# A decoder layer: how the q parts pass through DRAM, the order of the first loads, and where the context spectra are made

### What is the reference?

```python
def _L0_attn_ref(x, Wk, Wv, Wq, Wp, bp):      # 8 heads of 16 share one k and one v
    k = x @ Wk
    v = x @ Wv
    q = jnp.einsum('btc,qcd->bqtd', x, Wq)
    wei = jnp.einsum('bqtd,bsd->bqts', q, k) * scale
    wei = jnp.where(causal, wei, -jnp.inf)
    wei = jax.nn.softmax(wei, axis=-1)
    out = jnp.einsum('bqts,bsd->btqd', wei, v).reshape(b, t, -1)
    return out @ Wp + bp

def _L0_xattn_ref(queries, keys, values, ...):
    q = (queries @ Wq + bq).reshape(B, Lq, H, DK)
    k = (keys @ Wk + bk).reshape(B, Lk, H, DK)   # Lk = 77, padded with zeros to 512
    v = (values @ Wv + bv).reshape(B, Lk, H, DK)
    ...
    qf = jnp.fft.rfft(qt)
    kf = jnp.fft.rfft(kt)
    c = qf.real * kf.real + 1j * -(qf.imag * kf.imag)
    corr = jnp.fft.irfft(c, n=Lq).astype(qt.dtype)
    agg = _time_delay_agg_inference(vt, corr)    # softmax of the 12 best delays, shifted sums of v
    out = jnp.transpose(agg, (0, 3, 1, 2)).reshape(B, Lq, H * DK)
    return out @ Wo + bo

x = _layernorm(x + _L0_attn_ref(x, ...), axis=-1)
x = _layernorm(x + _L0_xattn_ref(x, ctx_1024, ctx_1024, ...), axis=-1)
x = _layernorm(x + _L0_ffn_ref(x, w_gate, w_up, w_down), axis=-1)   # a quantised gated FFN
```

### Which lines change?

Each of the three q parts of a batch is written to DRAM once, and the read repeats it with a stride of zero, where before the write repeated it. The first load of x is waited for before the context weights are issued; x of batch 1, the first 128 rows of the DFT table and the row bias are issued behind the bounce of batch 0; q and k of batch 1 are projected between the first max units, and `max_rows` 0 is sent in the midst of the bounce of batch 1. The context's k is made transposed for all batches at once (`ctx_kT`) and multiplied by Wq at the start (`ctx_kq`); in the slots of batch 0 `ctx_z` alone remains, four matmuls against the DFT table. The row sums of k that went with the spectrum's first column are taken by VectorE. Twelve instead of eight warm-up matmuls stand ahead of the max units, and one more ahead of 15 of the first 18 max units. The diff, cut to its core:

```diff
-PE_ONCE = {5: [("ctx_kf", 0)], 7: [("ctx_z", 0)], 8: [("ctx_kf", 1)], 10: [("ctx_z", 1)], 18: [("ctx_kf", 2)],
-           20: [("ctx_z", 2)], 21: [("ctx_kf", 3)], 23: [("ctx_z", 3)],
-           86: [("w_turn", 0)], 87: [("w_turn", 1)], 88: [("w_turn", 2)]}
+PE_ONCE = {7: [("ctx_z", 0)], 10: [("ctx_z", 1)], 20: [("ctx_z", 2)], 23: [("ctx_z", 3)], 86: [("w_turn", 0)], 87: [("w_turn", 1)], 88: [("w_turn", 2)]}
...
-FIRST_JOBS = [("q", 0), ("k", 0), ("v", 0), ("ctx_k",), ("ctx_vT",), ("ctx_vo",), ("q", 1), ("k", 1)]
-START_JOBS = FIRST_JOBS + [("max_rows", 0)]
+FIRST_JOBS = [("q", 0), ("k", 0), ("ctx_kT",), ("ctx_vT",), ("v", 0), ("ctx_vo",), ("ctx_kq",)]
+BESIDE = {(0, 3): ("q", 1), (0, 7): ("k", 1), (1, 1): ("max_rows", 0)}
+START_JOBS = FIRST_JOBS + list(BESIDE.values())
...
-                r, k = Q_PART.index(n), Q_PART.count(n)
-                a, d = qpart[b % 2][n][:, :], qdram[b, r]
-                sp.dma_start(bass.AP(tensor=d.tensor, offset=d.offset, ap=[[T, P], [P * T, k], [1, T]]),
-                             bass.AP(tensor=a.tensor, offset=a.offset, ap=[a.ap[0], [0, k], [1, T]]))\
-                    .then_inc(q_in_dram[n], 16)
+                sp.dma_start(qdram[b, n], qpart[b % 2][n][:, :]).then_inc(q_in_dram[n], 16)
...
-                sp.dma_start(qstack[b % 3][D * r:D * (r + k), :, :], qdram[b, r:r + k].rearrange("r d h q -> (r d) h q"))\
+                d = qdram[b, n]
+                sp.dma_start(qstack[b % 3][D * r:D * (r + k), :, :],
+                             bass.AP(tensor=d.tensor, offset=d.offset, ap=[[0, k], [NH * T, D], [1, NH * T]]))\
                     .then_inc(q_landed[b % 3], 16)
...
             sp.dma_start(xT[:, 0, :], xT_in[:, 0:T]).then_inc(s_x[0], 16)
+            sp.wait_ge(s_x[0], 16)
             sp.dma_start(weights[:, :, :].rearrange("p w c -> p (w c)"), weights_in).then_inc(s_cw, 16)
             sp.dma_start(ctxT[:, :, :], ctxT_in).then_inc(s_cw, 16)
             sp.dma_start(col_bias[:, :], col_bias_in).then_inc(s_cw, 16)
+            bounce(0)
+            sp.dma_start(xT[:, 1, :], xT_in[:, T:2 * T]).then_inc(s_x[1], 16)
+            sp.dma_start(dft[:, 0, :], dft_in[0:P, :]).then_inc(s_dft0, 16)
             load_bias()
-            sp.dma_start(xT[:, 1, :], xT_in[:, T:2 * T]).then_inc(s_x[1], 16)
-            bounce(0)
-            bounce(1)
-            max_rows(0)
+            bounce(1, 0)
             max_rows(1)
...
+                elif kind == "ctx_kT":
                     landed(act, job)
-                    if b >= 2:
-                        act.wait_ge(misc_filled, ORDER[("ctx_z", b - 2)] + 1)
-                    s.activation(kf0[:, b, 0:1], src[:, 0:1], ACT.Copy)
-                    s.activation(kfT[b % 2][:, :], src, ACT.Copy).then_inc(freed(job), 1)
+                    act.wait_ge(s_cw, 48)
+                    s.activation(ckT[:, :, :], src[:, 0:B * S2].rearrange("p (b s) -> p b s", b=B), ACT.Identity, bias=bk[:, 0:1])\
+                        .then_inc(freed(job), 1)
+                elif kind == "ctx_kq":
+                    landed(act, job)
+                    s.activation(kq[:, :, :], src[0:S2, :].rearrange("p (b c) -> p b c", b=B), ACT.Copy).then_inc(freed(job), 1)
...
             side(("q", 0))
+            second_part(("q", 0))
             side(("k", 0))
-            second_part(("q", 0))
+            side(("ctx_kT",))
             second_part(("k", 0))
-            for job in (("v", 0), ("ctx_vT",), ("q", 1), ("k", 1)):
-                side(job)
-            second_part(("q", 1))
-            second_part(("k", 1))
+            side(("ctx_vT",))
+            side(("v", 0))
             side(("ctx_vo",))
-            act.dma_start(dft[:, :, :], dft_in.rearrange("(n p) f -> p n f", p=P)).then_inc(s_dft, 16)
+            side(("ctx_kq",))
+            act.dma_start(dft[:, 1:NT, :], dft_in[P:T, :].rearrange("(n p) f -> p n f", p=P)).then_inc(s_dft, 16)
             act.dma_start(xT[:, 2, :], xT_in[:, 2 * T:3 * T]).then_inc(s_x[2], 16)
             act.dma_start(x[:, :, :, :], x_in.rearrange("b (n p) c -> p b n c", p=P)).then_inc(s_xn, 16)
+            side(("q", 1))
+            second_part(("q", 1))
+            side(("k", 1))
+            second_part(("k", 1))
             side(("max_rows", 0))
...
-                elif kind == "ctx_k":
-                    landed(dve, job)
-                    dve.wait_ge(s_bias, 16)
-                    v.tensor_tensor(ctxk[:, :, :], src[0:S2, :].rearrange("p (b c) -> p b c", b=B), bk_b, ALU.add)\
-                        .then_inc(freed(job), 1)
...
-            v.memset(vT[:, :, 0:SHIFT_ROWS - S2], 0.0)
-            ins = v.memset(kf0[:, :, :], 0.0)
-            ins.then_inc(s_const, 1)
+            v.memset(vT[:, :, 0:SHIFT_ROWS - S2], 0.0).then_inc(s_const, 1)
+            dve.wait_ge(s_parts, 16)
+            side(("q", 0))
+            dve.wait_ge(q2_made, 1)
+            v.tensor_tensor(qpart[0][2][:, :], qrest[0][:, :], qpart[0][1][:, :], ALU.subtract).then_inc(q3_first, 1)
+            side(("k", 0))
+            k_last(0)
             for i in range(3):
                 v.memset(kstack[i][NS:NS + 32, :], 1.0)
-            dve.wait_ge(s_parts, 16)
-            side(("q", 0))
-            side(("k", 0))
-            dve.wait_ge(q2_made, 1)
-            v.tensor_tensor(qpart[0][2][:, :], qrest[0][:, :], qpart[0][1][:, :], ALU.subtract).then_inc(q3_first, 1)
-            k_last(0)
-            side(("q", 1))
-            side(("k", 1))
-            side(("ctx_k",))
-            k_last(1)
+            link(v.memset(kf0[:, :, :], 0.0))
+            dve.wait_ge(misc_free[BANK[ORDER[("ctx_kT",)]]], free_count(ORDER[("ctx_kT",)]))
+            v.tensor_reduce(kf0[:, :, 0], ckT[:, :, :], AX.X, ALU.add).then_inc(kf0_made, 1)
...
                         side(job)
                 for unit in MAX_AT.get(n, []):
                     max_unit(*unit)
+                    if unit == (0, 6):
+                        side(("q", 1))
+                    if unit == (0, 10):
+                        side(("k", 1))
+                    if unit == (1, 2):
+                        k_last(1)
...
@@ -1092,6 +1092,8 @@
                 m = NMAX * k + i
                 if m >= 2:
                     pe.wait_ge(smax_read, m - 1)
+                if k < 2 and (k, i) in MAX_AT[-1] and (k, i) not in BESIDE:
+                    warm_up(3 + m % 2, 1)
                 for h in range(n):
...
+                    pe.wait_ge(s_dft, 16)
...
                         if f == 0:
+                            pe.wait_ge(kf0_made, 1)
                             last = mm(misc[:, 0:1], kf0[:, job[1], :], bqT[:, :], start=False, stop=True)
-                elif kind == "ctx_k":
+                elif kind == "ctx_kT":
                     pe.wait_ge(s_cw, 48)
+                    last = mm(misc[:, 0:B * S2], cwk[:, :], ctxT[:, :, :].rearrange("p b s -> p (b s)"), start=True, stop=True)
+                elif kind == "ctx_kq":
+                    done(pe, ("ctx_kT",))
                     for b in range(B):
-                        last = mm(misc[0:S2, P * b:P * (b + 1)], ctxT[:, b, :], cwk[:, :], start=True, stop=True)
+                        last = mm(misc[0:S2, P * b:P * (b + 1)], ckT[:, b, :], cwqT[:, :], start=True, stop=True)
                 elif kind == "ctx_vT":
                     last = mm(misc[:, 0:B * S2], cwv[:, :], ctxT[:, :, :].rearrange("p b s -> p (b s)"), start=True, stop=True)
...
-                elif kind == "ctx_kf":
-                    done(pe, ("ctx_k",))
-                    pe.wait_ge(s_dft, 16)
-                    last = mm(misc, ctxk[:, job[1], :], dft[0:S2, 0, :], start=True, stop=True)
                 elif kind == "ctx_z":
-                    done(pe, ("ctx_kf", job[1]))
-                    last = mm(misc, cwqT[:, :], kfT[job[1] % 2][:, :], start=True, stop=True)
+                    done(pe, ("ctx_kq",))
+                    pe.wait_ge(s_dft0, 16)
+                    last = mm(misc, kq[:, job[1], :], dft[0:S2, 0, :], start=True, stop=True)
...
@@ -1197,12 +1201,12 @@
             warm_up(5, 6)
             for job in FIRST_JOBS:
                 side(job)
-            warm_up(3, 8)
+            warm_up(3, 12)
             pe.wait_ge(s_const, 2)
             for unit in MAX_AT[-1]:
                 max_unit(*unit)
-                if unit == (1, 1):
-                    side(("max_rows", 0))
+                if unit in BESIDE:
+                    side(BESIDE[unit])
             warm_up(1, 4)
```

More of the change, by code:

```diff
@@ L129 @@
 ORDER = {j: n for n, j in enumerate(MISC)}
-START_BANKS = [6, 7, 0, 1, 2, 5]
+START_BANKS = [6, 7, 0, 1, 2, 5, 0, 6, 7, 0]
 def misc_banks():
-    banks = [START_BANKS[n % 6] for n in range(len(START_JOBS))]
+    banks = START_BANKS[:]
     other, held = 6, None
@@ L199, in decoder_layer @@
         wp, cwqT, cwk, cwv, cwo = (weights[:, i] for i in range(5))
-        row_bias = sb("row_bias", [P, 3, C])
-        bp, bo, bk = (row_bias[:, i] for i in range(3))
```

(33 more changed lines are left out.)

### Where does the old version spend its time?

How to read it: one execution, slowest core, us unless ns; L and a number is a source line. 1 busy time by engine, 2 the same in 40 slices (tenths; PEclk the granted TensorE clock), 3 DMA queues, 4 the chain that set the end, 5 groups by cost and what they waited for, 6 DMA issues and landing times.

```text
span 266.4 us, 3455 instructions
## 1 busy us (share of the span) xinstructions
PE 199.2 (75%) x1161; PEld 105.4 (40%) x1164; DVE 186.1 (70%) x419; ACT 141.3 (53%) x246; POOL 76.6 (29%) x106
## 2 busy tenths in 40 slices
PE   6968889989998999999968798635999600205980
PEld 2522434544654355644533523433444200102880
DVE  2558755574878757774673276796767999898992
ACT  2440055666766346643872201128698995797344
POOL 3020071222124502240225030054001489400083
PEclk9995579999999989998899989975799985555896
DMA  6579703044003630000000000200000000000013
GB/s 183 165 199 279 200 0 104 29 136 103 4 0 119 160 120 4 1 6 0 2 2 0 0 0 4 74 25 1 1 0 0 0 0 0 0 0 0 4 39 119
DMA packets 9585, 13.87 MB, mean 52 GB/s; under 512 B 956, under 2 KB 6556, under 8 KB 9184
## 3 DMA queue, kind: packets, MB, share of 16 engines
q1 hardware_dynamic: 8112, 11.21, 15.1%
q10 hardware_dynamic: 1456, 2.44, 3.2%
HBM read 9.35 MB, written 4.20 MB: 51 GB/s over the span
## 4 chain that ended last, share of the span: by engine, by line
PE 57%; DVE 27%; issue 9%; POOL 2%; DMA 2%; ACT 2%; ACTq 0%; POOLq 0%; DVEq 0%
PE ps L1097 7%; PE ps L1082 6%; PE ps L1107 6%; PE ps L1263 5%; DVE mneg L735 4%; PE ps L1275 4%; PE ps L1060 4%; DVE early_q L970 3%; PE ps L1181 3%; PE ps L1044 3%; PE ps L1098 2%; DVE stats L750 2%; DVE amax L965 2%; PE ps L1118 2%; DVE early_x L991 2%
## 5 line engine op out<-in xcount | busy, mean ns | idle before, releaser
L735 DVE TENSOR_REDUCE mneg<-ps 128x1 f32<-128x384 f32 (+3 forms) x88 | 54.2, 638 | 29.3 <-PE ps L1098 28.8
L531 ACT ACTIVATE early_p<-ps 128x384 f32<-128x384 f32 (+1 forms) x96 | 47.5, 526 | 35.1 <-PE ps L1060 21.9
L1097 PE MATMUL ps<-kstack,early_q 96*128 96x128 bf16 (+3 forms) x128 | 38.6, 338 | 7.1 <-DVE mneg L735 4.5
L487 POOL TENSOR_SCALAR_AFFINE_SELECT early_p<-early_p 128x512 f32<-128x512 f32 (+1 forms) x24 | 20.0, 834 | 61.6 <-ACT early_p L531 61.6
L1098 PE MATMUL ps<-maskb,identb 128*128 128x128 bf16 x128 | 27.9, 241 | 0.0
L1247 PE MATMUL ps<-ident,amax 128*128 128x128 f32 x10 | 3.6, 456 | 30.2 <-DVE amax L930 30.2
L1082 PE MATMUL ps<-early_p,vaug 128*32 128x512 f32 (+3 forms) x256 | 23.1, 457 | 1.4 <-POOL early_p L487 1.4
L1060 PE MATMUL ps<-early_q,kstack 99*128 99x512 bf16 (+1 forms) x64 | 23.1, 388 | 0.0
L1263 PE MATMUL ps<-early_z,wT 128*128 128x512 f32 x48 | 21.8, 607 | 1.6 <-ACT early_p L676 1.5
L1097 PEld LDWEIGHTS ps<-kstack,early_q 96*128 96x128 bf16 x128 | 13.4, 105 | 23.6 <-DVE mneg L735 14.9
L462 POOL TENSOR_SCALAR veps<-mv 128x4 f32<-128x4 f32 x12 | 4.2, 347 | 64.7 <-DVE mv L753 64.5
(11 more groups left out here) (172 smaller groups left out, 417.8 us busy)
## 6 DMA issues: line engine op xcount, KB each, us to landing
q_parts<-q SPq DMA_DIRECT2D x4, 384.0 KB, 2.6
early_q<-q_parts SPq DMA_DIRECT2D x4, 384.0 KB, 4.9
q_parts<-q SPq DMA_DIRECT2D x4, 256.0 KB, 2.2
early_q<-q_parts SPq DMA_DIRECT2D x4, 256.0 KB, 3.8
early_x<-in_dft_dram ACTq DMA_DIRECT2D x1, 1024.0 KB, 7.1
early_x<-in_idft_dram SPq DMA_DIRECT2D x1, 1024.0 KB, 6.5
out_dram<-early_z SPq DMA_DIRECT2D x4, 256.0 KB, 2.3
early_xT<-in_xT_dram SPq DMA_DIRECT2D x3, 256.0 KB, 4.1
```

The source lines that it names most:

```text
L487: g.affine_select(out=v, in_=v, compare_op=ALU.is_ge, fill=0.0, base=0, pattern=pattern, channel_multiplier=-1).then_inc(probs_ready, 1)
L531: s.activation(probs[:, n % RING, 0:w], ps[:, n % AHEAD, 0:w], ACT.Exp, scale=SCALE).then_inc(exp_done, 1)
L735: v.tensor_reduce(mneg[g][:, t, h:h + n], ps[:, 3 + m % 2, 0:n * w].rearrange("p (h s) -> p h s", h=n), AX.X, ALU.max, negate=True).then_i ...
L1097: mm(o, qstack[b % 3][0:NS, h0 + h, P * t:P * (t + 1)], kstack[b % 3][0:NS, 0:w], start=True, stop=False)
```

### How fast was the old version?

| what | value |
|---|---|
| time, median of 3 runs | 267.95 us (267.85 to 270.71) |
| profiled execution, its own time | 268.1 us |
| its span in the profile | 266.4 us |
| mean granted TensorE clock | 0.856 |
| TensorE (PE) busy | 199.2 us, 75% of the span |
| VectorE (DVE) busy | 186.1 us, 70% |
| ScalarE (ACT) busy | 141.3 us, 53% |
| GpSimd (POOL) busy | 76.6 us, 29% |
| chain that ended last, by engine | PE 57%, DVE 27%, issue 9%, DMA 2% |

### What was expected?

Bounds: the q stack wait to 18.70 us, TensorE and VectorE alternating in max units from 20 to 40 us, then TensorE. Sum: -2 + 1.3 - 2.5 - 3.3 + 1 = -5.5 us, giving 262.5 us, range 258.5 to 266.5.

### Did it help?

Run time went up by 16.2%.

The changed kernel takes 312.69 us (median; 311.21 to 315.96) against 267.97 us, a ratio of 1.162 with a 95% interval of 1.152 to 1.172. It is 45 us slower. Its profiled execution took 311.21 us with a span of 309.5 us. Some executions of either kernel were in a slower state, at a lower granted clock and 1 to 2% longer; the ratios and intervals here leave them out and the medians hold them, so a ratio isn't always the quotient of two medians.

What follows compares the result with a forecast made beforehand.

Steps and rivals of the forecast that it cites:

- Nothing waits for the later bounces: Bounces of q after batch 1's: they write less, but nothing waits for them, so no time was counted.
- The way to the other side: Max units: clock stays at half, TensorE becomes their bound, about 10 us longer, ending near 271 us; slower given 0.08.
- Start: Wait before the first max unit, 18.70 us: less DMA sharing and 384 KB fewer written take 2 us off.
- Max units: Between the max units: q and k of batch 1, about 2.2 us of VectorE work, cost 1.3 us.
- Clock: Up to 40 us: extra warm-ups hold the clock up through max units and first slots, giving back 2.5 us.
- Batch 0: Slots of batch 0: four spectrum matmuls of 0.92 us leave TensorE, and 3.3 us of it shows.
- Waiting for the stack of batch 1: Batch 1's q stack is bounced later, around the first max rows, its max units beginning at slot 1: 1 us of waiting.

Runs made afterwards that it cites:

- the mended kernel: The changed kernel with the q-part read walking its 16 rows outermost and the copies inside, stack rows and k's columns reordered to match: 272.79 us.

### Why was the prediction wrong?

**The main cause.** The forecast was 262.5 us and the kernel took 312.69. Nearly all of the loss is the read that repeats the q parts. Its access pattern has the copies (3, 2 or 1) outermost, and the read of three copies then ran on 3 of the 16 DMA engines: a DMA share of 0.19 and 55 GB/s. The kernel before, reading one contiguous region, had a share of 0.76 and 183 GB/s. With only the order of the pattern's dimensions turned, 16 rows outermost and the copies inside, the same bytes went over 16 engines (share 0.94, 195 GB/s) and the kernel took 272.79 us. With only the new write and read put into the kernel before, it took 298.92 us; with copies outermost but each at its own address, so that nothing was read twice, 300.27 us. So the pattern's form is the cause, and reading a row three times is not.

The Trainium skill, page "DMA: Bandwidth & Descriptors", section "Rules for kernel authors", says that a leading zero-stride broadcast of c copies confines the whole DMA to at most c engines. The share of 0.19 (3 of 16) agrees.

**The step that failed.** The prediction counted the bytes of the bounce (384 KB fewer written), took 2 us off the wait for the first q stack and allowed 1 us of waiting for the second. It had no term for the new read, and so gave it the duration of the old one. In fact the first max unit came 12.2 us later (30.87 against 18.70 us); with the copies inside it came at 20.96 us, so 9.9 of the 12.2 go with the form of the pattern. TensorE waited 9.19, 10.33 and 6.88 us for the stacks of batches 1, 2 and 3, 26.4 us where 1 was allowed. "Nothing waits for the later bounces" was read from a kernel whose reads were short.

**The way to the other side.** It was named as warm-up matmuls at half clock between the max units, ending near 271 us. That figure keeps the 2.5 us that a full clock was to give back; without them its own terms add up to 273.7. Half clock wasn't what made the kernel slower; the form of the DMA read wasn't considered at all.

**The other terms** did not bring the forecast 5.5 us either. With the copies moved inside the kernel took 1.014 times the kernel before; with ScalarE's loads issued later as well, 0.993 times (0.988 to 0.998), where 0.980 was forecast. One by one, with the copies inside (span 270.9 us against 266.4):

- Start, forecast 2 us earlier: the first max unit came at 20.96 us, 2.3 us later than before. ScalarE's three large loads had moved from 16.34 to 12.97 us, into the bounce of batch 0. With these loads issued later it came at 16.87 us, 1.8 us earlier than before, and the kernel took 265.41 us. So the 2 us were there to be had; the collision was missed. The start varies between runs: with the loads in the bounce and GpSimd's adds moved, the first max unit came at 19.29 us.
- Max units, forecast 1.3 us longer: from the first one to the last warm-ups they took 20.3 us instead of 13.7. Of the 6.6 us, 3.5 are four small VectorE operations that took 0.67, 1.18, 1.18 and 1.19 us instead of 0.17 each, while GpSimd added the row bias to x. With those adds moved away they took 0.17 again, and the stretch 17.9 us; with the loads later, which moves the adds too, 16.2 us. The q and k work of batch 1 is 2.2 us of VectorE's time there, and the prediction had let 0.9 us of it hide.
- Clock, forecast to hold through the max units: its mean was 0.76 from 21.17 to 41.28 us, part at 0.50 and part at 1.00, against 0.52 in the kernel before from 18.7 to 32 us. With the loads later it was 0.90 from 16.87 to 33.2 us. It did rise, but the max units got no shorter for it: with 15 warm-ups and q and k of batch 1 among them they took 16.2 us there, against 13.7 before.
- Batch 0, forecast 3.3 us shorter without the spectrum matmuls: from the first exponential to the end the mended kernel took 228.5 us (42.40 to 270.9), the kernel before 232.1 (34.33 to 266.4), 3.6 us less. That agreement is not worth much: the same stretch took 1.2 us less than before with the loads later (230.9) and 6.2 us less with the adds moved (225.9), so the size of this term stays open.
- Waiting for the stack of batch 1, forecast 1 us: with the mended read TensorE waited 1.4 us in all for stacks.

### What carries over to other kernels?

Before a DMA is priced by its bytes, look at the outermost dimension of both its access patterns: a repeat count of 3 in front put this read on 3 engines of 16 and one of 2 on 2 (shares of 0.19 and 0.13), and exchanging two dimensions of the pattern took 40 us off the kernel. In a trace, a low DMA share beside a long wait for a DMA is the sign. It can be hidden: at the start of this kernel, where ScalarE's loads ran beside the narrow read, the engines were full (1.05). And when loads or adds move earlier, see what they will run beside: here they met the bounce (a first max unit 2.3 us later instead of 1.8 us earlier) and VectorE's small operations (3.5 us).

### What did the runs show of the hardware that was not expected?

- A transfer queued behind a narrow read is held up with it: the store of a 128 KB part, issued behind the read of three copies, landed after 10.76 us, and after 9.26 and 9.72 us in the next two batches, where the median of all such stores in that kernel's profile is 1.7 us.
- Three VectorE operations on 128x16 elements took about 1.18 us each instead of 0.17 while GpSimd ran adds of 1.23 us each (4.92 us for four). Four reductions out of PSUM just before, beside GpSimd's subtraction of 1.15 us and the first of the adds, kept 0.69 us each (2.75 us for four). The Trainium skill, page "SBUF — State Buffer", section "SBUF: two separate sides", says that VectorE and GpSimd share a port pair which one of them holds for a whole instruction, and that VectorE needs it only in some operations; the 1.18 us against an add's 1.23 agrees.
